# Sixteen expert pairs: a tile for each, one scatter per pair after an on-chip sum of equal tokens, and weights on two queues

**Profile.** The page is one execution under the profiler, slowest core; times in us unless marked ns, Lnnn a source line. Parts: engine busy times, 40 slices in busy tenths (PEclk is TensorE's granted clock), DMA queues, the critical chain, the costliest instruction groups (busy, mean ns, idle before and its releaser), DMA issues. The chain is left out here.

```text
span 4845.9 us, 94133 instructions
## 1 busy us (share of the span) xinstructions
PE 4100.6 (85%) x27696; PEld 2614.8 (54%) x27696; DVE 3340.3 (69%) x6628; ACT 2755.2 (57%) x4213; POOL 2105.5 (43%) x1245
## 2 busy tenths in 40 slices
PE   7764999999999999848779899899987999999644
PEld 3322555555555555535534444444446888888421
DVE  8766999999999999936658888888873444344200
ACT  2222888888888888724457777777763333232100
POOL 6446999999999999944410000000001010000022
PEclk9876999999999999968889999999998999999876
DMA  4443222122222222138731111111114111110253
GB/s 139 159 155 105 69 76 62 51 81 69 76 72 73 72 77 68 35 81 247 229 111 47 43 43 43 44 43 43 43 37 103 41 34 37 34 47 15 81 142 90
DMA packets 436852, 377.44 MB, mean 78 GB/s; under 512 B 227731, under 2 KB 339117, under 8 KB 436778
## 3 DMA queue, kind: packets, MB, share of 16 engines
q1 hardware_dynamic: 430090, 360.14, 26.6%
q0 software_dynamic: 6688, 16.41, 1.3%
HBM read 234.56 MB, written 142.33 MB: 78 GB/s over the span
## 5 line engine op out<-in xcount | busy, mean ns | idle before, releaser
L335 DVE CUSTOM_DVE_ANT_0 first_negated<-first_ps_scores,first_masks 128x1024 f32<-128x1024 f32 x768 | 923.2, 1220 | 180.2 <-PE first_ps_scores L248 117.1
L387 ACT ACTIVATE first_probs<-first_negated,first_row_min 128x1024 f32<-128x1024 f32 x768 | 866.0, 1156 | 217.7 <-DVE first_row_min L335 202.3
L260 PE MATMUL first_ps_probs_t<-first_ident,first_probs 128*128 128x128 f32 x6144 | 836.5, 278 | 107.4 <-DVE first_probs_t L344 56.2
L260 PEld LDWEIGHTS first_ps_probs_t<-first_ident,first_probs 128*128 128x128 f32 x6144 | 713.3, 142 | 329.8 <-ACT first_probs L387 119.9
L898 POOL TENSOR_TENSOR lepe_total<-lepe_total,lepe_product 96x1024 f32<-96x1024 f32 x360 | 868.4, 2412 | 2.2
L888 POOL TENSOR_TENSOR lepe_product<-lepe_image,lepe_weights 96x1024 f32<-96x1024 f32 x360 | 698.6, 1942 | 25.9
L335 DVE CUSTOM_DVE_ANT_0 second_negated<-second_ps_scores,second_masks 128x128 f32<-128x128 f32 (+7 forms) x768 | 567.9, 753 | 192.6 <-PE second_ps_scores L248 169.2
L387 ACT ACTIVATE second_probs<-second_negated,second_row_min 128x128 f32<-128x128 f32 (+7 forms) x768 | 590.6, 779 | 120.6 <-DVE second_row_min L335 106.9
L260 PE MATMUL second_ps_probs_t<-second_ident,second_probs 128*128 128x128 f32 x3456 | 523.5, 279 | 63.2 <-ACT second_probs L387 62.8
L248 PE MATMUL first_ps_scores<-first_keys,first_queries 96*128 96x512 bf16 x1536 | 466.6, 385 | 73.1 <-DMA first_keys<-split_k 58.8
L396 ACT COPY first_probs_t<-first_ps_probs_t 128x512 f32<-128x512 f32 x768 | 414.2, 591 | 175.5 <-PE first_ps_probs_t L260 172.1
(11 more groups left out here) (205 smaller groups left out, 5720.2 us busy)
## 6 DMA issues: line engine op xcount, KB each, us to landing
first_masks<-mask SPq DMA_DIRECT2D x96, 512.0 KB, 7.4
pf_w_in<-w_gate_up SPq DMA_DIRECT2D x32, 696.0 KB
split_k<-pa_parts SPq DMA_DIRECT2D x96, 192.0 KB
first_queries<-split_q SPq DMA_DIRECT2D x96, 192.0 KB, 2.6
first_keys<-split_k SPq DMA_DIRECT2D x96, 192.0 KB, 2.7
split_k<-pc_parts SPq DMA_DIRECT2D x96, 192.0 KB, 3.0
second_queries<-split_q SPq DMA_DIRECT2D x96, 192.0 KB
second_keys<-split_k SPq DMA_DIRECT2D x96, 192.0 KB
```

What stands on the lines that cost most here:

```text
L260: tr = nc.tensor.transpose(ps_probs_t[:, h % RING, (b - first) * P:(b - first + 1) * P], probs[:, i % 2, b * P:(b + 1) * P], ident[:, :])
L335: nc.vector.tensor_tensor_reduce(negated[:, i % 2, 0:wide], ps_scores[:, i % 2, 0:wide], added, -1.0, 3.0e38, ALU.add, ALU.min, row_min[:, ...
L387: nc.scalar.activation(probs[:, i % 2, 0:wide], negated[:, i % 2, 0:wide], ACT.Exp, bias=row_min[:, i % items:i % items + 1], scale=-1.0). ...
```

**Starting point.**

| what | value |
|---|---|
| time, median of 3 (lowest to highest) | 4838.69 us (4829.95 to 4845.37) |
| the profiled execution: time, span | 4847.43 us, 4845.9 us |
| experts stage: first issue, end | 4551.8 us, 4845.9 us |
| PE busy over the span | 4100.6 us (85%) |
| PE, 4680 to 4700 us | 8.16 us of 20.00 |
| DMA share and rate, 4680 to 4700 us | 0.46, 123 GB/s |
| first product, 256 matmuls | 88.1 us busy |
| second product, 256 matmuls | 23.9 us busy |
| weights of one expert | 696 KB and 348 KB |

**Reference program.**

```python
E, I, K, CAP = 32, 464, 6, 48
xb = x[token_buf].reshape(E, CAP, H)
gu = jnp.einsum('ech,ehf->ecf', xb, W_gate_up)
g, u = jnp.split(gu, 2, axis=-1)
inter = jax.nn.silu(g) * u
yb = jnp.einsum('eci,eih->ech', inter, W_down)
yb = yb * w_buf.reshape(E, CAP, 1)
routed = jnp.zeros((T, H), x.dtype).at[token_buf].add(yb.reshape(E * CAP, H))
```

**Change tried.** Each of the 16 pairs has its own tile of gathered rows and its own tile of sums, and weights are held for six pairs. Rows of both experts are gathered by one indirect DMA of 112 rows. Gate and up weights are issued by SyncE, output weights by ScalarE, and both are laid out with consecutive rows of the matrix on one partition (2 of 3712 bytes, 4 of 768 bytes), which the turns match by a step in their source. Ahead of the pairs, a 112 x 112 matrix per pair is made that has a one wherever two rows have the same target token. The weighed rows are multiplied by it, so each row holds the sum of all rows of its token, and the second expert's row of a token that the first also has is sent out of bounds. One scatter of 112 rows per pair follows. The loop is unrolled.

```diff
-        SLOTS = 8
-        PAIR_SLOTS = SLOTS // 2
+        PAIRS = EXPERTS // 2
+        HELD = 6
+        EARLY = 4
-        x = [sb(f"x{n}", [BOTH, C + EXPERTS]) for n in range(PAIR_SLOTS)]
+        same = sb("same", [BOTH, PAIRS, BOTH])
+        x = sb("x", [BOTH, PAIRS, C + EXPERTS])
+        y = sb("y", [BOTH, 2, C])
+        y_sum = sb("y_sum", [BOTH, PAIRS, C])
...
+        def load_in(engine, m):
+            if m >= HELD:
+                engine.wait_ge(in_made, m - HELD + 1)
+            for e in range(2):
+                engine.dma_start(w_in[2 * (m % HELD) + e][:, :, :],
+                                 d["w_gate_up"][2 * m + e].rearrange("(p c) f -> p c f", c=CHUNKS)).then_inc(w_in_loaded[m % HELD], 16)
+
+        def load_out(engine, m):
+            if m >= HELD:
+                engine.wait_ge(out_made, m - HELD + 1)
+            for e in range(2):
+                engine.dma_start(w_out[2 * (m % HELD) + e][:, :, :],
+                                 d["w_out"][2 * m + e].rearrange("(p k) c -> p k c", k=INNER_CHUNKS)).then_inc(w_out_loaded[m % HELD], 16)
...
+                def gather(m):
+                    nc.gpsimd.indirect_dma_start(out=x[:, m, :], out_offset=None, in_=z_gates.rearrange("b t c -> (b t) c"),
+                                                 in_offset=bass.IndirectOffsetOnAxis(ap=row_at[:, m, 0:1], axis=0)).then_inc(gathered[m], 16)
+
+                def scatter(m):
+                    pool.wait_ge(y_sum_ready, m + 1)
+
+                    if m:
+                        pool.wait_ge(scattered, 16 * m)
+                    nc.gpsimd.indirect_dma_start(out=result.rearrange("b t c -> (b t) c"), out_offset=bass.IndirectOffsetOnAxis(ap=row_at[:, m, 1:2], axis=0),
+                                                 in_=y_sum[:, m, :], in_offset=None, bounds_check=TOKENS - 1, oob_is_err=False,
                                                  compute_op=ALU.add).then_inc(scattered, 16)
...
+                for m in range(2 * EARLY):
+                    gather(m)
+                pool.wait_ge(targets_made, 4)
+                for m in range(PAIRS):
+                    if m < PAIRS - 2 * EARLY:
+                        gather(m + 2 * EARLY)
+                    scatter(m)
...
+                def add_same(m):
+                    pe.wait_ge(y_ready, 2 * m + 2)
+                    nc.tensor.matmul(ps_y[:, m % 2, C:2 * C], same[:, m, :], y[:, m % 2, :], start=True, stop=True).then_inc(y_summed, 1)
...
+                for m in range(PAIRS):
+                    if m + 1 < PAIRS:
+                        turn(m + 1)
+                    go_in(m)
+                    if m > 0:
+                        turn_inter(m - 1)
+                    if m > 1:
+                        go_out(m - 2)
+                    if m > 2:
+                        add_same(m - 3)
...
+                for m in range(HELD):
+                    load_out(act, m)
+                copy_x(0)
+                for m in range(PAIRS):
+                    if m + 1 < PAIRS:
+                        copy_x(m + 1)
+                    take_silu(m)
+                    if m > 0:
+                        copy_inter(m - 1)
+                    if m > 1 and m - 2 + HELD < PAIRS:
+                        load_out(act, m - 2 + HELD)
...
+                for g in range(PAIRS // EARLY):
+                    dve.wait_ge(spread_made, g + 1)
+                    nc.vector.tensor_tensor(same[:, g * EARLY:(g + 1) * EARLY, :], ps_in[:, g // 2, g % 2, 0:EARLY * BOTH].rearrange("p (m s) -> p m s", s=BOTH),
+                                            spread(target, g), ALU.is_equal).then_inc(same_ready, 1)
...
+                def take_sum(m):
+                    dve.wait_ge(y_summed, m + 1)
+                    nc.vector.tensor_copy(y_sum[:, m, :], ps_y[:, m % 2, C:2 * C]).then_inc(y_sum_ready, 1)
```

More of the change, by code:

```diff
@@ L2117, in experts_phase @@
 def experts_phase(nc, d, z_gates, slots, result):
-    SLOTS = 8
-    PAIR_SLOTS = SLOTS // 2
-    GROUPS = EXPERTS // SLOTS
+    PAIRS = EXPERTS // 2
+    HELD = 6
+    EARLY = 4
     SIDE_AT = P // 2
@@ L2131, in experts_phase @@
         sem = phase_semaphores(nc, ctx, "pf")
-        def per_pair(label, items=1):
-            return Progress(sem(label), [1] * (items * PAIR_SLOTS))
         ident = sb("ident", [P, P])
[L2137 to L2142, removed]
-        x = [sb(f"x{n}", [BOTH, C + EXPERTS]) for n in range(PAIR_SLOTS)]
+        ones = sb("ones", [BOTH, BOTH])
+        sums = sb("sums", [BOTH, 3, EXPERTS])
+        row = sb("row", [BOTH, PAIRS])
+        lifted = sb("lifted", [BOTH, PAIRS])
+        target = sb("target", [BOTH, PAIRS])
+        twice = sb("twice", [BOTH, PAIRS])
+        same = sb("same", [BOTH, PAIRS, BOTH])
+        row_at = sb("row_at", [BOTH, PAIRS, 2], I32)
+        w_in = [sb(f"w_in{n}", [CHUNK, CHUNKS, 2 * INNER]) for n in range(2 * HELD)]
+        w_out = [sb(f"w_out{n}", [INNER_CHUNK, INNER_CHUNKS, C]) for n in range(2 * HELD)]
+        x = sb("x", [BOTH, PAIRS, C + EXPERTS])
         x_t = [sb(f"x_t{n}", [CHUNK, CHUNKS, BOTH]) for n in range(2)]
@@ L2147, in experts_phase @@
         inter_t = sb("inter_t", [INNER_CHUNK, 2, INNER_CHUNKS * BOTH])
-        y = [sb(f"y{n}", [BOTH, C]) for n in range(PAIR_SLOTS)]
+        y = sb("y", [BOTH, 2, C])
+        y_sum = sb("y_sum", [BOTH, PAIRS, C])
         ps_x = ps("ps_x", [CHUNK, BANK])
@@ L2154, in experts_phase @@
         ident_loaded, sums_loaded, rows_made = sem("ident_loaded"), sem("sums_loaded"), sem("rows_made")
-        x_cleared = sem("x_cleared")
-        w_loaded = [sem(f"w_loaded{n}") for n in range(SLOTS)]
-        gathered = [sem(f"gathered{n}") for n in range(PAIR_SLOTS)]
-        scattered = sem("scattered")
[L2159 to L2172, removed]
+        sums_cleared, ones_set, y_cleared = sem("sums_cleared"), sem("ones_set"), sem("y_cleared")
+        spread_set, spread_made, same_ready = sem("spread_set"), sem("spread_made"), sem("same_ready")
@@ new lines, in experts_phase @@
+        targets_made = sem("targets_made")
+        w_in_loaded = [sem(f"w_in_loaded{n}") for n in range(HELD)]
+        w_out_loaded = [sem(f"w_out_loaded{n}") for n in range(HELD)]
+        gathered = [sem(f"gathered{m}") for m in range(PAIRS)]
+        scattered = sem("scattered")
+        x_turned, x_t_ready = sem("x_turned"), sem("x_t_ready")
+        in_made = sem("in_made")
+        silu_ready, inter_ready = sem("silu_ready"), sem("inter_ready")
+        inter_turned, inter_t_ready = sem("inter_turned"), sem("inter_t_ready")
@@ L2174, in rows_of @@
+        out_made, y_ready = sem("out_made"), sem("y_ready")
+        y_summed, y_sum_ready = sem("y_summed"), sem("y_sum_ready")
         def rows_of(e, wide=False):
             return slice(SIDE_AT * e, SIDE_AT if wide and e == 0 else SIDE_AT * e + CAPACITY)
[L2177 to L2182, removed]
+        def load_in(engine, m):
[4 more added lines that the diff above has]
+                                 d["w_gate_up"][2 * m + e].rearrange("(p c) f -> p c f", c=CHUNKS)).then_inc(w_in_loaded[m % HELD], 16)
@@ L2186, in _ @@
             def _(sp):
-                sp.dma_start(sums[:, :, :], slots.rearrange("k (c e) -> c k e", e=EXPERTS)).then_inc(sums_loaded, 16)
+                sp.wait_ge(sums_cleared, 1)
+                for e in range(2):
+                    sp.dma_start(sums[rows_of(e), :, :], slots.rearrange("k (c e) -> c k e", e=EXPERTS)).then_inc(sums_loaded, 16)
                 sp.dma_start(ident[:, :], d["ident"]).then_inc(ident_loaded, 16)
[L2190 to L2206, removed]
+                for m in range(PAIRS):
+                    load_in(sp, m)
             @block.gpsimd
             def _(pool):
[L2210 to L2225, removed]
-                                                 compute_op=ALU.add).then_inc(scattered, 16)
@@ L2228, in _ @@
[L2228 to L2239, removed]
@@ L2240, in _ @@
-                pool.wait_ge(scattered, scattered_after(GROUPS - 1, SLOTS - 1))
+                def gather(m):
[7 more added lines that the diff above has]
+                                                 in_=y_sum[:, m, :], in_offset=None, bounds_check=TOKENS - 1, oob_is_err=False,
+                                                 compute_op=ALU.add).then_inc(scattered, 16)
@@ L2242, in _ @@
+                nc.gpsimd.memset(sums[STRIP:SIDE_AT, :, :], 0.0).then_inc(sums_cleared, 1)
+                pool.wait_ge(rows_made, 3)
+                for m in range(2 * EARLY):
[5 more added lines that the diff above has]
+                    scatter(m)
+                pool.wait_ge(scattered, 16 * PAIRS)
             @block.tensor
@@ L2243, in _ @@
             def _(pe):
-                for progress in (x_turned, in_made, inter_turned, out_made):
-                    pe.sem_inc(progress.sem, progress.credit)
                 pe.wait_ge(ident_loaded, 16)
[L2248 to L2254, removed]
-                    for c in range(CHUNKS):
```

(204 more changed lines are left out.)

**Forecast.** The prediction took a 17.0 us loop of waits to bound the experts stage, then weights and serial scatters: about 40 + 150 us and some 10 us of end, 200 us in place of 294, so 4740 us, range 4712 to 4778.

**Outcome.** The kernel now needs 1.0% less time.

The kernel takes 4787.25 us (median of 4 runs, 4781.30 to 4794.76) beside 4835.60 us before on the same chip. The ratio is 0.9897 (95% interval 0.9884 to 0.9911): faster by 1.0%, some 48 us, half of what was forecast. The span of the profiled execution is 4787.1 us; its experts stage begins with the first weight issue at 4547.4 us and so lasts 240 us in place of 294 us. (These 54 us overstate the gain a little: the profiled execution before was 12 us above the median of its runs.)

The account below looks back on a forecast made before the run.

Parts of the forecast that it names:

- The loop through the gather: Experts stage: a chain of waits repeating every 17.0 us; with a tile per pair the 6.6 us gather leaves it.
- 10.4 us of work a pair: Experts stage: about what stays per pair once the gather's 6.6 us and the issues around it leave the loop.
- the 150 us in its sum: Experts stage: about the time of the sixteen scatters, one per pair, at 9 to 10 us each under load.
- The weights take 147 us: Experts stage: weight loads of 2.14 MB a pair at 233 GB/s, 9.2 us a pair, 147 us in all.
- the DMA share of 0.59: Experts stage before: share where one queue ran ahead of every buffer, at 153 GB/s, which would be 14 us a pair.
- A second queue helps: Weight loads: two queues and rows two to four times as long should raise the DMA share, estimated at 0.9.
- The first scatter leaves about 40 us into the stage: Experts stage: scatters begin some 40 us in, because the first sum needs three pairs.
- 10 us of end: Experts stage: some 10 us of end, added to about 40 + 150 us for a 200 us stage.
- A scatter of 112 rows takes 9 to 10 us under load: Experts stage: time of each scatter, once per pair instead of twice; 48 rows took 7.3 us under load, 3.6 alone.
- the forecast's way to a slower kernel: Scatter time grows with rows, near 16 us each; sixteen take 253 us, kernel ends at 4850 us; chance of slower 0.03.
- The comparison of targets is hidden: Start of the experts stage: VectorE's comparison of targets is hidden behind the first weights; no size given.

**Where the prediction was right and where it failed.**

The forecast was 4740 us, within 4712 to 4778 us; the kernel took 4787.25 us beside 4835.60 us before. The direction was right, and the gain was about half of what was forecast. The main cause is that the output weights, in transfers of 116 rows, moved over 4 of the 16 DMA engines: cut into 112 and 4 rows, they let the kernel finish in 4739.45 us.

- **The loop through the gather is gone: right, with a size off.** Before, a gather waited until an older pair's tile was free, and a pair took 17.0 us. With a tile for each pair TensorE does steps of 6.0 us where nothing holds it. The forecast left 10.4 us of work a pair, which is 166 us for sixteen and more than the 150 us in its sum; in the shorter steps the first product took 3.26 us in place of 5.53 us. With the loads as before and the rest of the change (tiles, one scatter a pair, the sum on chip, the unrolled loop), the kernel took 4803.52 us, 31 us less than before.
- **The weights take 147 us: this step failed, and it is the main cause of the missing gain.** The forecast took the DMA share of 0.59 for a limit of the one queue, and let two queues and longer rows lift it to 0.9, to 233 GB/s and 9.2 us a pair. In the changed kernel the weights moved from the first issue (4547.4 us) until about 4763 us, some 215 us, 13.4 us a pair. The limit was the number of DMA engines that the output weights use. Their transfers have 116 rows; alone they moved 101 GB/s at a share of 0.26, and the packets count as if 4 of 16 engines worked. With the same transfers cut into 112 and 4 rows and nothing else changed, the weights took some 164 us and the kernel 4739.45 us: those 48 us were the missing gain. The Trainium skill, "DMA: Bandwidth & Descriptors", section "Why a DMA increments its semaphore by 16 and not by 1", takes the largest number of engines up to 16 that divides the slowest dimension of both sides, which is 4 for 116; these numbers agree. The trace before had shown it: within the 20 us whose mean share was 0.59, stretches of 2 to 3 us stood at 0.94 to 1.00 (243 to 248 GB/s) and others at 0.27 to 0.28 (96 to 97 GB/s). One queue could fill the engines; the output weights left most of them idle.
- **A second queue helps: it did not.** With all weights on SyncE's queue and the rest as changed, the kernel took 4786.40 us. The 68.4 us that ScalarE spent in its first twelve issues look like the cause in the chain of waits, but in that run its first copy came after 12.5 us and the time stayed; TensorE then waited 73.0 us for weights. The hold was how the slow output weights showed, not what made the stage long. The Trainium skill, the same page, section "Issuing engines are not separate DMA queues", says that issuing from several engines only saves time on the issuing sequencer; the two times agree.
- **The first scatter leaves about 40 us into the stage: wrong, 93 us.** The forecast counted three pairs from the first weights on, and did not see that ScalarE had to pass twelve issues before its first copy. Of the forecast's sum, 40 us to the first scatter, 150 us of scatters and 10 us of end, the changed kernel took 93, 140 and 7 us. With all weights on SyncE's queue the first scatter left after 65 us and the kernel took as long, so the late start alone did not set the time: the pairs then came at the pace of the weights.
- **A scatter of 112 rows takes 9 to 10 us under load: it depends on the load.** In the changed kernel scatters in line followed every 7.5 us beside weights and every 3.5 to 4.2 us alone, and the first eight waited for sums instead. So the 140 us agree with the forecast's 150 us by luck: they were set mostly by the weights. With the DMA engines full, in the run with 112 and 4 rows, scatters followed every 14 to 15 us. That is near the 16 us of the forecast's way to a slower kernel, but not for its reason, the rows: alone 48 rows took 3.3 to 3.8 us and 112 rows 3.5 to 4.2 us. No run had 48 rows beside full engines.
- **The comparison of targets is hidden: right.** Its four products lay at 4559.8 to 4565.1 us, and the first pair's product at 4616.9 us.

That the run with 112 and 4 rows lands on the forecast time is in part chance: its weights took some 164 us and not 147 us, its first scatter left at 55 us and not at 40 us, and its scatters were slower under load but faster at the end.

**What to carry to other kernels.**

When a transfer is slow with nothing in its way, read the DMA share in short stretches, best where it moves alone: a mean of 0.59 hid stretches near 1.00 and others at 0.27. A share of 0.26 can mean that a quarter of the engines work; here the packet counts and the cut into 112 and 4 rows bore that out. A second queue won nothing against it and longer rows 17 us, while a number of rows that all engines can divide among them won 48 us. When an engine's own issues stand in the chain of waits, move the issues away before blaming the engine: here the wait only moved from ScalarE to TensorE. A serial scatter grows with what else moves, so its time has to be taken at the load that the change will make.

**What the runs showed of the hardware that was not expected.**

- The issue of a weight load can hold the engine that issues it. The first five output loads of ScalarE passed in 3 us (4547.45 to 4550.47 us), the sixth held it 28.31 us, and later ones, with nothing else moving, 3.75 us each, which is 348 KB at some 95 GB/s.
- With full DMA engines the share reads 1.02 to 1.04, at 220 to 253 GB/s over 20 us: some 14 to 16 GB/s an engine, where 4 engines alone moved 25 GB/s each.
- A scatter that adds 112 rows kept the next one waiting 2.0 to 2.8 us, once 4.2 us, with no weights beside it, 5.8 to 6.0 us beside the weights of the changed kernel, and 9.4 to 12.6 us with the DMA share at 1.03.
- In the changed kernel TensorE's first product of a pair took 3.3 us at a granted clock of 1.00 (2.4 GHz) when steps followed without a gap. Behind waits of 7 to 49 us it took 5.3 to 6.5 us, with a mean clock of 0.50 to 0.61 over the product (0.50 is 1.2 GHz). So the long waits cost a second time, in the step behind them.
